# Three-product projections, and residuals and final rows moved between engines, in a vision-tower kernel

**Trace summary.** The page is one execution under the profiler, slowest core; times in us unless marked ns, Lnnn a source line. Parts: engine busy times, 40 slices in busy tenths (PEclk is TensorE's granted clock), DMA queues, the critical chain, the costliest instruction groups (busy, mean ns, idle before and its releaser), DMA issues. The chain is left out here.

```text
span 5069.6 us, 126410 instructions
## 1 busy us (share of the span) xinstructions
PE 4384.7 (86%) x40651; PEld 4053.8 (80%) x40875; DVE 3804.1 (75%) x9957; ACT 2277.4 (45%) x6341; POOL 2648.8 (52%) x3708
## 2 busy tenths in 40 slices
PE   5999989899998989989899998987113999999999
PEld 5888878788887878878788888886113999999999
DVE  4577878787887878878797887877467666666665
ACT  2555555555555555555555555554000222222222
POOL 1245656565565655656565565655501555555554
PEclk9999999999999999999999999998556999999999
DMA  2234545454454544545454454542201222222222
GB/s 60 55 63 73 81 70 82 70 81 69 72 81 67 83 71 74 78 64 86 67 82 73 72 82 68 83 71 54 51 7 32 44 45 44 44 44 43 45 44 39
DMA packets 325943, 318.94 MB, mean 63 GB/s; under 512 B 104932, under 2 KB 318728, under 8 KB 325384
## 3 DMA queue, kind: packets, MB, share of 16 engines
q1 hardware_dynamic: 288040, 263.76, 32.6%
q0 software_dynamic: 37616, 51.37, 6.3%
HBM read 83.49 MB, written 128.89 MB: 42 GB/s over the span
## 5 line engine op out<-in xcount | busy, mean ns | idle before, releaser
L653 PE MATMUL bank<-xw,w1T 128*128 128x224 f32 x5376 | 1145.8, 357 | 4.6 <-DMA xw<-in_xw 4.6
L653 PEld LDWEIGHTS bank<-xw,w1T 128*128 128x128 f32 x5376 | 975.7, 192 | 10.3 <-DMA xw<-in_xw 4.8
L53 POOL TENSOR_TENSOR pdot<-pdot 1x1 f32<-1x1 f32 x966 | 191.5, 198 | 1215.7 <-ACT osq L579 722.5
L1364 ACT ACTIVATE hT<-p_h,b 128x256 f32<-128x256 f32 x784 | 328.7, 471 | 825.3 <-PE p_h L72 825.2
L641 ACT ACTIVATE vst<-bank 112x256 f32 (+1 forms) x224 | 85.8, 383 | 1138.9 <-DVE qsh L948 1138.9
L539 POOL TENSOR_TENSOR pwo<-pwi,mhalf 112x4 f32<-112x4 f32 x224 | 227.7, 1016 | 458.7 <-DVE pwi L249 458.7
L70 PE MATMUL p_h<-xh,w1h 128*128 128x256 f32 x1568 | 446.0, 284 | 4.8 <-DVE xl L63 4.8
L70 PE MATMUL p_y<-w2h,hth 128*128 128x256 f32 x1568 | 448.7, 286 | 0.0
L71 PE MATMUL p_h<-xl,w1h 128*128 128x256 f32 x1568 | 445.5, 284 | 0.0
L72 PE MATMUL p_h<-xh,w1l 128*128 128x256 f32 x1568 | 445.4, 284 | 0.0
L72 PE MATMUL p_y<-w2h,htl 128*128 128x256 f32 x1568 | 440.9, 281 | 0.0
(11 more groups left out here) (269 smaller groups left out, 13415.0 us busy)
## 6 DMA issues: line engine op xcount, KB each, us to landing
xw<-in_xw SPq DMA_DIRECT2D x225, 224.0 KB
kblk<-klin SPq DMA_DIRECT2D x896, 56.0 KB
vblk<-vlin SPq DMA_DIRECT2D x896, 56.0 KB, 2.0
x_scratch<-x SPq DMA_DIRECT2D x224, 224.0 KB
out_h<-bs SPq DMA_DIRECT2D x224, 224.0 KB
w_scratch<-wsv SPq DMA_DIRECT2D x224, 0.9 KB
xg<-x_scratch,ix POOLq DMA_INDIRECT x196, 2.8
out_h<-ym,ix POOLq DMA_INDIRECT x196, 3.9
```

What stands on the lines that cost most here:

```text
L653: ins = nc.tensor.matmul(P[:, m * STEP:(m + 1) * STEP], w1T[:, k, f + m, :], xw[:, e, k, :], start=(k == 0), stop=(k == KC - 1))
L1364: ins = nc.scalar.activation(hT[:, hb, :], P_H[n][:, m * 256:(m + 1) * 256], ACT.Gelu_apprx_tanh, bias=b1[:, hb:hb + 1])
```

**Timings so far.**

| what | before |
| --- | --- |
| median time | 5051.51 us |
| the profiled execution's own time, and its span | 5071.4 us, 5069.6 us |
| busy over the span: TensorE, VectorE, ScalarE, GpSimd | 86%, 75%, 45%, 52% |
| busy in 2000 to 3000 us: TensorE, VectorE, ScalarE, GpSimd | 905.7, 813.7, 555.7, 582.2 us |
| projections (L653), busy, all 5376 records | 1145.8 us |
| one step: scale operation of L253 at 2083.34 and again at 2097.27 us | 13.93 us |
| idle time marked in that step on VectorE | 0.50 + 0.32 + 0.20 us |
| idle time marked in that step on TensorE | 0.83 + 0.31 us |

**Task.**

```python
qkv  = x @ w1.T + b1                      # 256 -> 3 x 256
attn = softmax(Q @ K.T / scale + pos + mask) @ V      # per 4x4 window and head
h    = concat(cls, attn @ w2.T + b2)
xn   = rmsnorm(layernorm(h)) * g_pre
q, k, v = xn @ w_qkv                      # linear attention, 4 heads of 32
ctx  = softmax(k over tokens) @ v
h    = h + layernorm(h) + rmsnorm((softmax(q) * s) @ ctx @ w_out + b_out) * g_out
x2   = layernorm(h);  w = x2 @ wr         # router weights
h    = h + x2; the top half of the tokens by w gets  w * ffn(x2)  added
```

**Change tried.** The input rows and `w1` are cut into parts: ScalarE copies the upper part of the next step's input (`xh`), GpSimd subtracts to get the lower part (`xl`), and the projections become three products of parts; so do the linear keys. The remainders `ol` and `xnl` are computed by VectorE straight from PSUM instead of by GpSimd from a full copy in SBUF, so the copies `oT` and `xnT` go; the reordering that was in the copy of `oT` moves into the write of the transpose. The final rows `x2` and `bs` become scale-and-bias operations of ScalarE, with two small operations of VectorE that prepare scale and bias, instead of a VectorE normalization and a GpSimd addition. VectorE's transpose of v now stands ahead of the router product.

```diff
 # GpSimd
+                    if "proj" in on:
+                        at(pool, "xh_d", F)
+                        at(pool, "v_ps", F - 1)
+                        nc.gpsimd.tensor_tensor(xl[:], xw[:, e], xh[:].bitcast(F32), ALU.subtract).then_inc(S["xs_d"], 1)
...
-                        nc.gpsimd.tensor_tensor(ol[:], oT[:], oh[:].bitcast(F32), ALU.subtract).then_inc(S["ol_d"], 1)
-                        nc.gpsimd.tensor_tensor(xnl[:], xnT[:], xnh[:].bitcast(F32), ALU.subtract).then_inc(S["xl_d"], 1)
-                        nc.gpsimd.tensor_tensor(bs[:, o], h2[:], x2[:, o], ALU.add).then_inc(S["bs_d"], 1)
 # ScalarE
+                def upper_x(e):
+                    return nc.scalar.activation(xh[:], xw[:, e], ACT.Copy).then_inc(S["xh_d"], 1)
...
-                        for o in (oT, oh):
-                            for m in range(2):
-                                ins = nc.scalar.activation(
-                                    o[:, m, :].rearrange("p (r w c) -> p r w c", r=WS, c=WS),
-                                    P_PV[:, m * STEP:(m + 1) * STEP].rearrange("p (w r c) -> p r w c", r=WS, c=WS),
-                                    ACT.Copy)
+                        nc.scalar.activation(oh[:].rearrange("p m t -> p (m t)"), P_PV[:, 0:2 * STEP], ACT.Copy)\
+                            .then_inc(S["o_t"], 1)       # now behind the copy of qTs
...
-                        for x in (xnT, xnh):
-                            ins = nc.scalar.activation(x[:].rearrange("p k t -> p (k t)"), P_T[:, 0:KC * STEP], ACT.Copy)
+                        nc.scalar.activation(xnh[:].rearrange("p k t -> p (k t)"), P_T[:, 0:KC * STEP], ACT.Copy)\
+                            .then_inc(S["xnt"], 1)
+                    if "fin" in on:
+                        s, o = F - OUTLAG - 1, 1 - e
+                        at(act, "r2_n", s)
+                        at(act, "w_dn", s - 2)
+                        stored(act, o, s)
+                        for t in range(2):
+                            ins = nc.scalar.activation(x2[:, o, t, :], h2[:, t, :], ACT.Identity, bias=nm2[:, t:t + 1],
+                                                       scale=r2[:, t:t + 1])
+                        ins.then_inc(S["x2_d"], 1)
+                        for t in range(2):
+                            ins = nc.scalar.activation(bs[:, o, t, :], h2[:, t, :], ACT.Identity, bias=nm2[:, t:t + 1],
+                                                       scale=r2p[:, t:t + 1])
+                        ins.then_inc(S["bs_d"], 1)
+                    if "proj" in on:
+                        at(act, "v_ps", F)
+                        at(act, "xs_d", F)
+                        act.wait_ge(x_ld[1 - e], (F - e) * 8 + 16 + (16 if e else 0))
+                        upper_x(1 - e)
 # TensorE
-                            ins = nc.tensor.matmul(P[:, m * STEP:(m + 1) * STEP], w1T[:, k, f + m, :],
-                                                   xw[:, e, k, :],
-                                                   start=(k == 0), stop=(k == KC - 1))
+                            ins = split_matmul(nc, P[:, m * STEP:(m + 1) * STEP], [w[:, k, f + m, :] for w in (w1h, w1l)],
+                                               [x[:, k, :] for x in (xh, xl)], k == 0, k == KC - 1)
...
-                ins = nc.tensor.matmul(P_LK[:, 0:STEP], wlin[:, k, 256:384], xnT[:, k, :],
-                                       start=(k == 0), stop=(k == KC - 1))
+                ins = split_matmul(nc, P_LK[:, 0:STEP], [w[:, k, 256:384] for w in (wlh, wll)],
+                                   [x[:, k, :] for x in (xnh, xnl)], k == 0, k == KC - 1)
 # VectorE, behind the operation that writes ou
+                        at(dve, "o_t", s)
+                        nc.vector.tensor_tensor(ol[:].rearrange("p m t -> p (m t)"), P_PV[:, 0:2 * STEP],
+                                                oh[:].rearrange("p m t -> p (m t)").bitcast(F32), ALU.subtract)\
+                            .then_inc(S["ol_d"], 1)
+                        at(dve, "r2_p", s)
+                        nc.vector.tensor_scalar(r2p[:], r2[:], 1.0, None, ALU.add)
+                        nc.vector.scalar_tensor_tensor(out=nm2[:], in0=mv2[:, :, 0], scalar=-1.0, in1=r2[:],
+                                                       op0=ALU.mult, op1=ALU.mult).then_inc(S["r2_n"], 1)
+                        at(dve, "xnt", s)
+                        nc.vector.tensor_tensor(xnl[:].rearrange("p k t -> p (k t)"), P_T[:, 0:KC * STEP],
+                                                xnh[:].rearrange("p k t -> p (k t)").bitcast(F32), ALU.subtract)\
+                            .then_inc(S["xl_d"], 1)
+                        nc.vector.transpose(vlin[:, e, :], P_QV[:, 0:2 * STEP]).then_inc(S["vb"], 1)
-                            ins = nc.vector.tensor_scalar(x2[:, o, t, :], h2[:, t, :], mv2[:, t, 0:1], r2[:, t:t + 1],
-                                                          ALU.subtract, ALU.mult)
+                        at(dve, "x2_d", s)
                         ...                               # the router product
```

More of the change, by code:

```diff
@@ L133, in attention_program @@
         P_QV, P_K, P_SC, P_PV, P_W2, P_T, P_LIN, P_LK = bank
-        w1T = sb("w1T", [128, KC, 6, 128]); b1c = sb("b1c", [128, 6])
+        w1h = sb("aw1h", [128, KC, 6, 128], F32R); w1l = sb("aw1l", [128, KC, 6, 128], F32R); b1c = sb("b1c", [128, 6])
         b2r = sb("b2r", [128, C]); b2p = sb("b2p", [96, 2, C], BF16); thirty = sb("thirty", [96, TT], BF16)
@@ L139, in attention_program @@
         ident = sb("ident", [128, 128])
-        gpre = sb("gpre", [128, KC]); wlin = sb("wlin", [128, KC, 3 * HID])
+        gpre = sb("gpre", [128, KC])
         wout = sb("wout", [128, C]); hmask = sb("hmask", [128, 128])
@@ L144, in attention_program @@
         xw = sb("xw", [128, 2, KC, STEP])
+        xh = sb("xph", [128, KC, STEP], F32R); xl = sb("xpl", [128, KC, STEP], F32R)
         qlin = sb("qlin", [128, 2, 2, STEP]); klin = sb("klin", [128, 2, 2, STEP]); vlin = sb("vlin", [128, 2, 2 * STEP])
@@ L149, in attention_program @@
         pT = sb("pT", [128, 2 * NJ, BLK]); onat = sb("o_nat", [128, 2, C])
-        oT = sb("oT", [128, 2, STEP])
         bst = sb("bst", [TT, 2, 6]); mv = sb("mv", [TT, 2, 2])
@@ L154, in attention_program @@
         mhalf = sb("mhalf", [TT, 4]); asc = sb("asc", [TT, 2]); nm = sb("nm", [TT, 2, 2])
-        xn = sb("xn", [TT, 2, C]); xnT = sb("xnT", [128, KC, STEP])
+        xn = sb("xn", [TT, 2, C])
         s1 = sb("s1", [TT, RING * 2 * C]); qTs = sb("qTs", [128, RING * STEP])
@@ L180, in attention_program @@
         vst = sb("vst", [TT, 2 * NWR + 1, HID]); kN = sb("kN", [TT, 2, 4 * 128])
+        w1T = kT[:, 0:KC * 6 * 128].rearrange("p (k f n) -> p k f n", k=KC, f=6)
+        wlin = kT[:, KC * 6 * 128:KC * (6 * 128 + 3 * HID)].rearrange("p (k n) -> p k n", k=KC)
         kmx = sb("kmx", [128, 2]); nkmx = sb("nkmx", [128, 1]); ksum = sb("ksum", [128, 1]); krc = sb("krc", [128, 1])
@@ L185, in attention_program @@
         w2h = sb("tw2h", [128, KC, C], F32R); w2l = sb("tw2l", [128, KC, C], F32R)
-        wlh = sb("wlh", [128, KC, 256], F32R); wll = sb("wll", [128, KC, 256], F32R)
+        wlh = sb("wlh", [128, KC, 3 * HID], F32R); wll = sb("wll", [128, KC, 3 * HID], F32R)
         xnh = sb("xnh", [128, KC, STEP], F32R); xnl = sb("xnl", [128, KC, STEP], F32R)
@@ L192, in attention_program @@
         h2 = sb("h2", [TT, 2, C]); bst2 = sb("bst2", [TT, 2, 6]); mv2 = sb("mv2", [TT, 2, 2]); r2 = sb("r2", [TT, 2])
+        r2p = sb("r2p", [TT, 2]); nm2 = sb("nm2", [TT, 2])
         x2 = sb("x2", [TT, 2, 2, C]); bs = sb("bs", [TT, 2, 2, C]); wj = sb("wj", [TT, 2, C])
@@ L200, in attention_program @@
         steps = dict(tensor="q_ps k_ps v_ps sc_ps pt_ps pv_ps ot_ps w2_ps tx_ps lin_ps lk_ps tq_ps o2_ps".split(),
-                     scalar="qb k_lin sm_e p_t o_t xnt v_cp k_cp qm_e q_t o2_q xn_d s1_d".split(),
-                     vector="vb sm_s sm_p o_n ln_v v2_d ln_s qm_s qm_d u_d x2_d w_dn".split(),
-                     gpsimd="ln_p or_p r2_p qc_h qc_d xl_d ol_d h2_d bs_d".split())
+                     scalar="qb k_lin sm_e p_t o_t xnt v_cp k_cp qm_e q_t o2_q xn_d s1_d xh_d x2_d bs_d".split(),
+                     vector="vb sm_s sm_p o_n ln_v v2_d ln_s qm_s qm_d u_d w_dn r2_n ol_d xl_d".split(),
+                     gpsimd="ln_p or_p r2_p qc_h qc_d xs_d h2_d".split())
         for n in sum(steps.values(), []) + ("or_c x_ld0 x_ld1 w_ld ini sm_c ln_c qm_c o2_c st_d0 st_d1 ctx_m ctx_e ctx_t "
@@ L229, in credit @@
                 eng.sem_inc(S[n], CR)
-        loads = [(w1T[:], "w1T"), (b1c[:], "b1c"), (w2T, "w2T"), (b2r[:], "b2r"), (posr, "posr"), (mraw, "mask"),
-                 (ident[:], "ident"), (gpre[:], "gpre"), (wlin[:], "wlin"), (wout[:], "wout"), (hmask[:], "hmask"),
+        loads = [(w1T, "w1T"), (b1c[:], "b1c"), (w2T, "w2T"), (b2r[:], "b2r"), (posr, "posr"), (mraw, "mask"),
```

(90 more changed lines are left out.)

**Outcome.** Change in run time: +2.0%.

The changed kernel takes 5156.32 us in the median (5136.63 to 5160.37, four runs) against 5055.74 for the kernel before in the same comparison (5051.17 to 5061.58): ratio 1.0195, 95% interval 1.0175 to 1.0215. The profiled execution has a span of 5158.3 us. The difference arises in the attention stage: VectorE's last transpose of v starts at 3576 us instead of 3467. What follows it is some 20 us shorter, so 89 us remain between the two profiled spans.

What follows compares the result with a forecast made beforehand. VectorE was to set the attention step, repeated some 224 times: net minus 0.3 to 0.4 us each, or 70 to 90 us, with about plus 1 us for 16 batches' context; 5051 minus about 76 gives 4975 us, range 4850 to 5070.

Steps and rivals of the forecast that it cites:

- VectorE's sum: Attention step on VectorE: normalization lost, subtractions and tiny operations added, plus 0.4 us; router product may save 0.8; net minus 0.3 to 0.4.
- credited the router product with the loss of its GpSimd neighbour: VectorE's router product, halves of 0.43 and 1.36 us, may save 0.8 us per step if GpSimd's overlap is the cause.
- TensorE saves 1.5 us per step: Attention step on TensorE: twelve projection products fall from 5.1 to about 3.8 us, two linear-key products from 0.9 to about 0.65.
- VectorE would set the step: Attention step: TensorE gains 1.5 us, VectorE hardly gains, so VectorE stays longer and sets the new step.
- ScalarE has room outside the context step: Attention stage: ScalarE takes on about 1.3 us net per step but has room, except in each batch's context step.
- The context step at about 1 us per image: Context step of each batch: three more ScalarE operations stand ahead of its copies, about plus 1 us for 16 batches.
- The strongest other side: Attention step: router product stays slow, VectorE 0.4 us longer and waiting for ScalarE's normalized rows; about 5140 us; slower had 0.18.

**Why the prediction was wrong.**

It forecast 4975 us with 74% for faster, and 5156 came. Its steps one by one:

- **The step that failed: VectorE's sum, minus 0.3 to 0.4 us per step, put `qs` at no change.** `qs` is VectorE's product of two tiles that both lie in SBUF. The terms that the sum lists came as said: the router product fell from 816 to 421 ns per half, two subtractions cost 0.62 us each, the two small operations 0.16 each. But `qs`, which the diff does not touch, went from 1.15 to 2.00 us, which turns the sum into about plus 0.5 us per step. The change puts a GpSimd subtraction of 1.13 us straight ahead of GpSimd's addition h2, and `qs` stands beside exactly that pair. The forecast knew the effect: it credited the router product with the loss of its GpSimd neighbour. It did not ask which VectorE instruction would get a new one.
- **This collision is the main cause of the slowdown, by two runs.** The kernel before with nothing but an idle GpSimd subtraction at that place became slower by 1.74%, 88 us, of the 1.95% of the change; the changed kernel with its GpSimd subtraction cut to 8 columns came back to 0.9996 of the kernel before. The wait that carries it is TensorE's for `o_nat`, the attention output, which VectorE writes behind `qs`: 6 us before, 174 in the changed kernel, 66 with the subtraction cut, 93 with the idle one added, in some 200 steps each. With `qs` only moved three instructions down VectorE's list, `qs` took 0.48 us and the changed kernel 0.9928 of the kernel before.
- **TensorE saves 1.5 us per step: mis-sized, it is about 0.7.** The forecast took 0.42 us for a full product from the length of a merged record and 0.11 for a part from the distance of two starts. By the distance of starts four full products took 1.53 us, so the twelve 4.6 and not 5.1; the 36 parts take 4.0 and not 3.8; the linear keys went from 0.76 to 0.67. The sum did not use this term, since VectorE was to set the step.
- **VectorE would set the step: only in part.** TensorE's new wait for `o_nat` bears it out for the changed kernel. But with `qs` moved down the list in both kernels the changed one's ordinary steps were shorter by 3.1 us in twelve, 0.26 each, so even with VectorE relieved most of TensorE's 0.7 us did not show.
- **ScalarE has room outside the context step: not borne out.** TensorE's wait for ScalarE's copy `pT` of the transposed softmax rose from 0.32 to 0.69 us per step, and VectorE waits 0.47 us per step for ScalarE's upper part `xnh` and final rows x2, where it waited for neither before. The sum put both at nothing. They stayed when the subtraction was cut or `qs` moved, and no run took them away, so their price in time is open; they are a likely reason why no gain is left where the collision is gone.
- **The context step at about 1 us per image: mis-sized.** Read as 1 us for each of 16 images it is 16 us in all (the middle of the forecast's 70 to 90 us less these 16 would have been 4987 and not 4975). With ScalarE's five operations moved behind the context copies, and nothing else, the changed kernel gained 49 us, about 3 us per image. The operations hold up the first copies by 1.9 us. TensorE waits there a median of 2.04 us for the exponential in place of 1.62 and then about 2.2 us for the first copy in place of 0.3, and its granted clock falls to 0.50, for about 7 us in most images. How much of the 49 us is the clock's is open: filling the first wait with products kept the clock at 1.00 but did not change the whole time measurably.
- **The strongest other side named a slow router product, waits for ScalarE's normalized rows and a time of 5140 us.** The time was near by luck: the router product lost its slowness entirely, and the waits for those rows, though they came (0.20 us per step for x2), were still there when the loss was gone.

The two losses, about 100 and 49 us as each was taken away alone, are more than the 100 us lost in all. By the distances in the profiled executions they are 5.3 and 3.1 us per image of 7.6, so the rest of the change is worth little, about 1 us per image, if the two add up, which no run tried.

The Trainium skill's page "SBUF — State Buffer", section "Who interferes with whom", says that VectorE's second read port is the one GpSimd uses, under an exclusive lock, that a VectorE instruction with two SBUF inputs contends with a GpSimd instruction that reads SBUF, and that one with at most one SBUF input, outside the two-port modes, does not contend with GpSimd. The trace agrees on whom it hits: `qs` took 0.42 us with neither GpSimd instruction beside it and up to 2.61 with both, while `o_nat`, 512 columns whose large input is in PSUM, took 0.68 to 0.69 us in all 168 steps in which h2 ran beside it (the changed kernel with `qs` moved down the list). That `qs` waited for two GpSimd instructions in a row, as it mostly did, the section does not say. One instruction with a single SBUF tile as input did get longer: VectorE's normalization x2 in the kernel before took 0.40 to 1.35 us; whether it ran in one of those modes no run shows. What PSUM as the source of the two new subtractions saved is not shown either: they took 0.61 to 0.63 us, but no h2 and no GpSimd subtraction ran beside them, but for a single case.

**What to carry to other kernels.**

When work moves on or off GpSimd, list for each step the VectorE instructions with two SBUF inputs and what GpSimd runs beside them, before and after; price those, not only the instructions in the diff. A GpSimd instruction joined to another makes one long run out of two, and a VectorE instruction that meets it may wait for both; moving that instruction three places in its own engine's list gained 0.9% in the kernel before and 2.6% in the changed one. Measure the time of a product by one rule, from start to start, on both sides of a comparison. And an operation added to an engine with room on average is not free in the one step where others wait on that engine's order.

**What the runs showed of the hardware.**

- A VectorE instruction that stands still beside GpSimd shows as busy, not as idle: `qs` is recorded with 0.42 to 2.61 us for the same 256 columns. Neither VectorE's busy share (75% and 74%) nor its own waits show the loss. The mean of the group against its own minimum does, and so does the wait of the next engine, TensorE's for `o_nat` (6 and 174 us).
- VectorE's instruction usually did not get in between two GpSimd instructions that follow each other at once: of 188 that met both, 142 ended after the second. In the 46 where it got in (one of 1.00 us is shown below), the second GpSimd instruction took 1.46 to 1.48 us, in the others 1.25 to 1.29.

GpSimd in the timeline after, in such a step:

```profile
2150.52 1.12 POOL L512 TENSOR_TENSOR xpl<-xw,xph 128x448 fp32r<-128x448 f32 x1
2151.62 1.46 POOL L518 TENSOR_TENSOR h<-ou,s 112x512 f32<-112x512 f32 x1
```

and VectorE beside it:

```profile
2150.94 1.00 DVE L868 TENSOR_TENSOR qs<-qex,qrc 112x256 f32<-112x256 f32 x1
```

- TensorE's granted clock fell behind waits of a few microseconds. In the context step of the changed kernel TensorE waited about 2.0 us and, eight transposes later, about 2.2 us again, and the products behind ran at a granted clock of 0.50, which is 1.2 GHz, in 15 of 16 images (mean 321 ns instead of 280). With the second wait mostly gone (ScalarE's five operations behind the copies) it fell in 11 of 16, for a shorter time. With waits of about 1.6 and 0.3 us, in the kernel before, it stayed at 1.00 in 14 of 16, and the other two had a first wait of 3.3 and 3.9 us. With products put into the first wait it stayed at 1.00 in 15 of 16.
